# One combined load for the first two weight chunks, three at a time after it, and two fillers ahead of the first product

## What was changed

The first load now holds chunks 0 and 1 whole (512 KB); four loads of three chunks and one of four follow it. Only chunk 0 is still copied, subtracted and multiplied by halves, and both of its halves wait for the one load; chunk 1 is worked whole. The fillers behind each half of chunk 0 are gone, and two fillers stand ahead of chunk 0 where one stood.

```diff
-HALVED = 2
 HALVES = [slice(0, HD1 // 2), slice(HD1 // 2, HD1)]
-W1_LOADS = [1, 1, 2, 3, 3, 3, 3]
-W1_FIRST = [HALVED + sum(W1_LOADS[:i]) for i in range(len(W1_LOADS))]
-LOAD_OF_CHUNK = [None] * HALVED + [i for i, n in enumerate(W1_LOADS) for _ in range(n)]
+W1_LOADS = [2, 3, 3, 3, 3, 4]
+W1_FIRST = [sum(W1_LOADS[:i]) for i in range(len(W1_LOADS))]
+LOAD_OF_CHUNK = [i for i, n in enumerate(W1_LOADS) for _ in range(n)]
 
 def pieces_through(k):
-    return 2 * HALVED + k - HALVED + 1
+    return 2 + k
@@ sync
             sp.dma_start(z_rows[:, :], z_t).then_inc(z_in, 16)
-            for k in range(HALVED):
-                for h, cols in enumerate(HALVES):
-                    sp.dma_start(w1_raw[:, k, cols], w1_t[:, k, cols]).then_inc(w1_half_in[k][h], 16)
             for i in range(len(W1_LOADS)):
                 load_w1(i)
@@ tensor
-            def fc1_halved_chunk(k):
-                pe.wait_ge(onehot_ready, k + 1)
+            def fc1_first_chunk():
+                pe.wait_ge(onehot_ready, 1)
                 for h, blocks in enumerate((range(0, M2), range(M2, M1))):
 
-                    pe.wait_ge(w1_hi_ready, 2 * k + h + 1)
+                    pe.wait_ge(w1_hi_ready, h + 1)
                     for m in blocks:
-                        fc1_product(m, k, w1_hi, k == 0, False)
-                    pe.wait_ge(w1_lo_ready, 2 * k + h + 1)
+                        fc1_product(m, 0, w1_hi, True, False)
+                    pe.wait_ge(w1_lo_ready, h + 1)
                     for m in blocks:
-                        last = fc1_product(m, k, w1_lo, False, False)
-
-                    if k == 0:
-                        fill(1)
+                        last = fc1_product(m, 0, w1_lo, False, False)
                 last.then_inc(onehot_used, 1)
@@
-            fill(1)
-            for k in range(HALVED):
-                fc1_halved_chunk(k)
-            for k in range(HALVED, TAIL_START):
+            fill(2)
+            fc1_first_chunk()
+            for k in range(1, TAIL_START):
                 fc1_chunk(k)
             fc1_last_chunks()
@@ scalar
-            for k in range(HALVED):
-                for h, cols in enumerate(HALVES):
-                    act.wait_ge(w1_half_in[k][h], 16)
-                    nc.scalar.activation(w1_hi[:, k, cols], w1_raw[:, k, cols],
-                                         ACT.Copy).then_inc(w1_hi_ready, 1)
-            for k in range(HALVED, CHUNKS):
+            act.wait_ge(w1_in[0], 16)
+            for cols in HALVES:
+                nc.scalar.activation(w1_hi[:, 0, cols], w1_raw[:, 0, cols],
+                                     ACT.Copy).then_inc(w1_hi_ready, 1)
+            for k in range(1, CHUNKS):
@@ vector
-            for k in range(HALVED):
-                make_onehot(k)
-                for h, cols in enumerate(HALVES):
-                    split_lo(k, cols, w1_half_in[k][h], 2 * k + h + 1)
-            for k in range(HALVED, CHUNKS):
+            make_onehot(0)
+            for h, cols in enumerate(HALVES):
+                split_lo(0, cols, w1_in[0], h + 1)
+            for k in range(1, CHUNKS):
                 make_onehot(k)
                 split_lo(k, slice(0, HD1), w1_in[LOAD_OF_CHUNK[k]], pieces_through(k))
```

More of the change, by code:

```diff
@@ L30 @@
 TAIL_START = CHUNKS - 3
-HALVED = 2
 HALVES = [slice(0, HD1 // 2), slice(HD1 // 2, HD1)]
-W1_LOADS = [1, 1, 2, 3, 3, 3, 3]
-W1_FIRST = [HALVED + sum(W1_LOADS[:i]) for i in range(len(W1_LOADS))]
-LOAD_OF_CHUNK = [None] * HALVED + [i for i, n in enumerate(W1_LOADS) for _ in range(n)]
+W1_LOADS = [2, 3, 3, 3, 3, 4]
+W1_FIRST = [sum(W1_LOADS[:i]) for i in range(len(W1_LOADS))]
+LOAD_OF_CHUNK = [i for i, n in enumerate(W1_LOADS) for _ in range(n)]
 def pieces_through(k):
-    return 2 * HALVED + k - HALVED + 1
+    return 2 + k
 WARM_UP = 6
 FILL = TB // 2
-assert HALVED + sum(W1_LOADS) == CHUNKS and M1 == 2 * M2 and P == NG * CG
+assert sum(W1_LOADS) == CHUNKS and M1 == 2 * M2 and P == NG * CG
 PARTS = 2
@@ L121, in mlp_kernel @@
         z_spread = sem("z_spread")
-        w1_half_in = [[sem(f"w1_half_in{k}_{h}") for h in range(2)] for k in range(HALVED)]
         w1_in = [sem(f"w1_in{i}") for i in range(len(W1_LOADS))]
```

## The program it belongs to

```python
oh = one_hot(z, 48).reshape(4096, 2304)
x = relu(bn(oh @ w1.T + b1))              # 2304 -> 512
x = relu(bn(x @ w2.T + b2))               # 512 -> 256
for i in range(2):                        # residual blocks, 256 -> 256 -> 256
    h = relu(bn(x @ rw1[i].T + rb1[i]))
    x = relu(bn(h @ rw2[i].T + rb2[i]) + x)
return (x @ wout.T + bout).reshape(-1)
```

## Baseline

| | |
|---|---|
| Time, median of 3 runs | 65.95 us (65.82 to 66.14) |
| Profiled execution | 65.67 us, of which the cores' spans are 63.2 to 63.7 us |
| TensorE matmul busy | 94% of the span, 260 instructions |
| VectorE, ScalarE busy | 48%, 42% |
| HBM read | 6.43 MB, nearly all of it in the first 24 us |
| Chain that ended last | PE 89%, DMA 4%, DVE 2%, ACT 1% |

### One profiled run, no edit

How to read it: one execution, slowest core, us unless ns; L and a number is a source line. 1 busy time by engine, 2 the same in 40 slices (tenths; PEclk the granted TensorE clock), 3 DMA queues, 4 the chain that set the end, 5 groups by cost and what they waited for, 6 DMA issues and landing times.

```text
span 63.5 us, 725 instructions; the slowest of 8 cores (63.2 to 63.7 us)
## 1 busy us (share of the span) xinstructions
PE 59.7 (94%) x260; PEld 46.7 (74%) x260; DVE 30.3 (48%) x60; ACT 26.5 (42%) x49; POOL 1.3 (2%) x7
## 2 busy tenths in 40 slices
PE   5967999999999999999999999999999999999960
PEld 1224788888888888888888888888888888888410
DVE  3339977799999999997800000000000145005500
ACT  5315333718668730001000666050455455664570
POOL 6200000000000000000000000000000000000000
PEclk9999999999999999999999999999999999999999
DMA  0779999999997994000000000000000000000000
GB/s 0 134 192 153 224 257 271 306 352 310 310 364 253 374 374 183 8 0 0 0 0 0 0 0 0 0 0 0 0 10 0 0 0 0 0 0 0 0 0 1
DMA packets 2089, 6.47 MB, mean 102 GB/s; under 512 B 500, under 2 KB 1014, under 8 KB 1958
## 3 DMA queue, kind: packets, MB, share of 16 engines
q1 hardware_dynamic: 2086, 6.43, 34.2%
HBM read 6.43 MB, written 0.00 MB: 101 GB/s over the span
## 4 chain that ended last, share of the span: by engine, by line
PE 89%; DMA 4%; DVE 2%; ACT 1%; issue 1%; DVEq 0%
PE fc_ps L197 52%; PE fc_ps L248 16%; PE even_ps L248 11%; PE odd_ps L248 5%; DMA z_rows<-z_t 4%; PE odd_ps L286 2%; PE fc_ps L286 1%; DVE onehot L355 1%; ACT y_row L343 1%; DVE z_exact L406 1%; PE even_ps L263 1%; PE odd_ps L202 0%; DVEq L351 0%
## 5 line engine op out<-in xcount | busy, mean ns | idle before, releaser
L197 PE MATMUL fc_ps<-onehot,w_hi 128*128 128x512 f32 x72 | 21.5, 396 | 0.4 <-DVE onehot L355 0.4
L197 PE MATMUL fc_ps<-onehot,w_lo 128*128 128x512 f32 x72 | 21.2, 392 | 0.0
L197 PEld LDWEIGHTS fc_ps<-onehot,w_hi 128*128 128x128 f32 x72 | 13.3, 188 | 3.5 <-DVE onehot L355 0.8
L197 PEld LDWEIGHTS fc_ps<-onehot,w_lo 128*128 128x128 f32 x72 | 13.5, 188 | 3.0
L363 DVE TENSOR_TENSOR w_lo<-w_raw,w_hi 128x512 fp32r<-128x512 f32 (+1 forms) x20 | 12.7, 635 | 1.4 <-ACT w_hi L308 1.3
L422 DVE SCALAR_TENSOR_TENSOR presum<-even_ps,bn_scale,x 128x256 f32<-128x256 f32 x4 | 1.8, 484 | 23.2 <-PE even_ps L248 23.2
L308 ACT ACTIVATE w_hi<-w_raw 128x512 fp32r<-128x512 f32 x16 | 9.1, 624 | 6.5 <-DMA w_raw<-w_t 6.5
L355 DVE TENSOR_SCALAR onehot<-even_ps,cats 128x512 fp32r<-128x512 f32 x12 | 9.0, 747 | 0.6 <-PE even_ps L263 0.6
L294 ACT ACTIVATE h<-fc_ps,bn_shift,bn_scale 128x512 f32<-128x512 f32 x4 | 3.1, 782 | 6.9 <-PE fc_ps L197 6.9
L336 ACT ACTIVATE x<-presum,bn_shift 128x256 f32<-128x256 f32 x8 | 3.8, 511 | 4.0 <-DVE presum L422 4.0
L355 DVE TENSOR_SCALAR onehot<-odd_ps,cats 128x512 fp32r<-128x512 f32 x6 | 4.5, 753 | 0.0
(11 more groups left out here) (45 smaller groups left out, 29.4 us busy)
## 6 DMA issues: line engine op xcount, KB each, us to landing
w_raw<-w_t SPq DMA_DIRECT2D x4, 768.0 KB, 12.3
dense_w<-dense_t SPq DMA_DIRECT2D x1, 1536.0 KB, 17.2
w_raw<-w_t SPq DMA_DIRECT2D x4, 128.0 KB, 3.8
w_raw<-w_t SPq DMA_DIRECT2D x2, 256.0 KB, 5.6
w_raw<-w_t SPq DMA_DIRECT2D x1, 512.0 KB, 7.5
z_rows<-z_t SPq DMA_DIRECT2D x1, 96.0 KB, 2.7
vectors<-bn_vectors SPq DMA_DIRECT2D x1, 35.0 KB, 14.4
y<-y_row SPq DMA_DIRECT2D x2, 1.0 KB
```

Source lines behind the costliest of these rows:

```text
L197: return nc.tensor.matmul(fc1_ps[m][:, :], w[:, k, cols], onehot[:, k % SLOTS, :], start=first, stop=last)
```

## A guess before measuring

TensorE was taken as the bound from its first w1 product: landing at 5.7 us, first weight load about 6.2 us, plus 3.7 us puts chunk 2 at 9.9 us, 0.5 us later, hence 66.4 us, range 65.7 to 67.4.

## Measured

The edit cost 6.6% of the run time.

The changed kernel takes 70.36 us (median of 4 runs, 69.88 to 70.41) against 65.91 us before (4 runs, 65.82 to 66.14): a ratio of 1.066 with a 95% interval of 1.062 to 1.070, slower by 4.45 us. The profiled execution took 70.37 us.

A forecast was written before the change was run, and what follows sets the result against it.

The forecast's parts named there:

- TensorE is the bound: From the first w1 product on: no idle stretch between chunk 2 and fc1's end; chunk 2's start, 9.41 us before, counts.
- The early waits and fillers: Between 5.01 and 9.41 us: 16 products took 4.40 us against 3.68 us in steady state; nearly all 0.72 us goes.
- one load of larger packets would be there at 5.7 us: First load: 393 KB more at 300 GB/s adds 1.3 us to the 4.40 us landing of the first 128 KB.
- break-even of 5.2 us: First load: landing time of the 512 KB at which the change would neither gain nor lose.
- The clock as a side branch: Before the first product: about 1 us idle; if it holds TensorE slower, a microsecond or more added, to about 67.5 us.
- the central sum: Start of w1 products: first weight load about 6.2 us, chunk 2 at 9.9 us, 0.5 us later than before.
- The load of three chunks behind it: Second w1 load: 786 KB, 2.6 us at 300 GB/s, lands near 8.3 us and isn't waited for.
- The fillers and chunk 1 in one piece: Start of w1 products: two fillers count within the 0.72 us; copies and subtractions of halves, 0.42 us each, keep ahead of TensorE.

## Review

### Why the kernel became slower, and where the prediction was wrong

The cause is the first load. Chunks 0 and 1 arrive as one load of 512 KB, the first product can't start before all of it is there, and on one core of each pair of neighbours (0 and 1, 2 and 3, 4 and 5, 6 and 7) it lands at 7.1 to 7.5 us. Before, the first 128 KB were enough, and they were there at 3.4 to 4.8 us. The late start then costs a second time: TensorE, idle for 2.3 to 3.5 us, begins at its lower rate on three of the four late cores and falls to it soon after the start on the fourth. With all loads put back and the rest of the change kept the kernel took 66.25 us, a ratio of 1.003 to before; with only the later loads put back it took 70.30 us, as slow as with the whole change. The two differ in the first 512 KB alone, by 4.05 us.

On core 2, the slowest, the sum is: the first weight load moved from 5.01 to 8.03 us, +3.0 us; the removed waits and fillers give back about 0.85 us (in the kernel before, the span ends 63.7 - 5.01 = 58.7 us after the first weight load; in the changed kernel with a long run of fillers in front, where products ran at the full rate, it ended 66.5 - 8.65 = 57.85 us after it); the slow rate adds 2.6 us (68.5 - 8.03 = 60.5 us, against 57.85 us). Together 3.0 - 0.85 + 2.6 = +4.8 us, and the span went from 63.7 to 68.5 us. The forecast was 66.4 us, with a range of 65.7 to 67.4 us; 70.36 us were measured. The direction was right, the size wasn't.

Point by point:

- **TensorE is the bound, and what counts is when the products start.** Right. In the chain of waits after, the 144 products follow the first load with no wait between them.
- **The early waits and fillers are worth 0.72 us, which the change gives back.** Right in size; the sum above gives 0.85 us.
- **Four halves landed by 7.57 us, but one load of larger packets would be there at 5.7 us.** This is the step that failed first. It put a rate from later in the kernel, 300 GB/s, on the extra 393 KB, and one landing time on all eight cores. The cores split in two groups, at 5.0 to 5.2 us and at 7.1 to 7.5 us, and 5.7 us was the time of none. Three of the four early cores bear out even its break-even of 5.2 us: cores 1, 3 and 6 landed at 5.0 to 5.2 us and kept their spans (63.6 to 63.7 us), while core 5, with 5.2 us, took 65.4 us. The metric is the slowest core, and there the 512 KB took about as long as the four halves had (6.6 to 7.6 us over the eight cores), whose end at 7.57 us on core 2 was read from the trace and set aside. A first product that used to wait for the first quarter of them now waits for the last byte. The split was there to be read in the trace before, too: the first 128 KB landed at 3.4 to 3.7 us on cores 0, 3, 5 and 7 and at 4.2 to 4.8 us on their neighbours. There it cost little, since the one-hot tile and the work ahead of it let no core's first product begin before 4.9 us anyway. Core 2's copy began at 4.40 us, and that of its neighbour, core 3:

```profile
3.64 0.42 ACT L304 ACTIVATE w_hi<-w_raw 128x256 fp32r<-128x256 f32 x1 [1.41 <-DMA w_raw<-w_t]
```

- **The clock as a side branch: idle time of 1 us, and a microsecond or more if it held the array back, to about 67.5 us.** The mechanism was named but left out of the central sum, the range ended just below its 67.5 us, and its size was too small. The idle time was 2.3 to 3.5 us on the late cores, and the products were 0.43 us apart instead of 0.23 us for some 5 us on cores 0, 2 and 7. With 28 fillers in front of the products, and nothing else changed, the kernel took 68.34 us: the spacing was 0.23 us from the first product, and core 0 ended 2.4 us earlier although it started 0.22 us later.
- **The load of three chunks behind it lands near 8.3 us and isn't waited for.** Right for the cores that set the time, but only because their start is late: the load landed at 9.6 to 10.3 us there, and chunk 2 began at 12.9 us or later. On two early cores it was waited for, by some 0.2 us. With the four half loads back and the larger later loads kept, the products started near 5 us, ran at the full rate by 7 us on every core, and then waited 0.35 to 2.35 us for chunk 2, whose load landed at 9.9 to 11.4 us. That kernel took 2.5% more than before (1.9 to 3.2%).
- **The fillers and chunk 1 in one piece.** The prediction gave them no cost, only their part in the 0.72 us gained. Nearly right: with the changed fillers alone the kernel took 65.94 us, a ratio of 1.0005, and with chunk 1 whole as well 66.25 us, 0.3% more than before.

What makes one core of a pair late is not settled. With the later loads held back until the first had landed, the late cores still had it at 6.6 us against 4.9 to 5.3 us (one execution), so it doesn't take a queue of the core's own later loads; those loads or the neighbour's can account for the last 0.5 to 0.9 us at most. That it was always one of two neighbours, and that both move data at that time, points to something the two share, although the cores share no data. Between 3 and 4 us of the changed kernel's span core 2 moved 209 GB/s and core 3 344 GB/s:

```profile
3.00:4.00 1.00, 1.00 (x5) 0.29 (x4) 0.34 (x1) 0.00 (x0) 0.00 (x0) 1.00 1.08 209
```

```profile
3.00:4.00 1.00, 1.00 (x5) 0.28 (x4) 0.28 (x1) 0.00 (x0) 0.00 (x0) 1.00 1.05 344
```

The Trainium skill's page "HBM Reference", section "Specifications (TRN2)", says that the two cores of a pair share their memory's bandwidth, and that each gets about half with both streaming. The pairing in these runs agrees with the sharing; the even halves don't show in this stretch, 209 against 344 GB/s. The other three pairs had 250 and 358, 205 and 344, and 242 and 365 GB/s in that stretch. No run with one core of a pair silent was made, and the times here count from each core's own first instruction, so a neighbour that starts a little sooner and is served first would look the same. The sharing is argued and not shown.

Of the clock, the rows show core 2 at 0.50 to 0.54 between 7 and 14 us, its lower level of 1.2 GHz, after a stretch without any product. The last of its small products before the gap had begun 0.21 to 0.22 us apart (at 3.73 and 3.95 us, the filler behind them at 4.16 us), so it lost the full rate in the gap. Cores 0 and 7 had begun theirs 0.42 us apart and were at the lower rate on both sides of the gap. Core 4, at 0.42 us too before a gap of 2.44 us, began its first products 0.23 us apart and was at the lower rate from 9.2 to 12.9 us, with a clock of 0.50 between 10 and 12 us. With the 28 fillers all eight cores had the full rate from the first product on. Core 0 shows 1.00 in the same stretch, with products just as far apart (8.20 to 9.90 us for four weight loads, 0.43 us each). The Trainium skill's page "TensorE: Matmul & The Clock Gate", section "Seeing it yourself", warns that these clock records can be unreliable; core 0 is a case of it, and the spacing of the products is what to go by.

### What to carry to other kernels

The load that a kernel's first work waits for should hold no more than that work needs: count the bytes ahead of the first instruction on the slowest core, not the packets' efficiency. Read a landing time on all cores before you use it, as the cores can differ where their spans don't, and don't replace one that the trace shows by a rate from a later stretch. When a start moves back, add what the idle gap does to TensorE's rate, and ask which later wait the old start would meet.

### What the runs showed of the hardware that was not expected

- The same 512 KB load, issued 1.16 us after each core's first instruction, landed at 5.0 to 5.2 us on four cores and at 7.1 to 7.5 us on the other four, one of each pair of neighbours. In three further kernels with the same first load it was 4.9 to 5.9 us on four cores each, and 6.6 us or 7.1 to 7.9 us on the others.
- Which core of a pair is late goes with something in how the two were started. In all 16 pairs of these four traces the late core is the one whose trace begins 12 to 13 us ahead of the kernel's first instruction, and its neighbour's begins over 1000 us ahead. It is the same in the four pairs of the kernel before for the first 128 KB, with the neighbours' traces beginning 188 us ahead or more. What in the start does it isn't shown.
- On a late core the sixteen parts of one load reported between 4.77 and 7.48 us; on its neighbour between 4.33 and 5.18 us. The spread of the parts, not their mean, set the start.
- Core 5 had its load at 5.20 us and was idle for only 0.46 us, but its products too began 0.43 us apart, and its span was 65.4 us; core 3, with its load at the same time, was idle for 1.20 us, had full rate and 63.6 us. Before the gap core 5 had been at the lower rate (products 0.42 us apart) and core 3 at the full one (0.21 us). Cores 1 and 6 had been at the lower rate as well and still began at the full one, after 0.29 and 0.27 us, so whether an early core pays depends on more than the length of its gap.
